# Cross-attention with a routed low-rank feed-forward on one core: output weights split by token halves, prologue orders on VectorE and GpSimd, last batch's low parts and sums on VectorE

## The chip, the core and the metric

The kernel runs on one core of a Trainium2 chip. The metric is the device time of one execution in microseconds (us), the median over several executions. A core has TensorE (PE in the profile: matmuls, with their weight loads listed as PEld), VectorE (DVE), ScalarE (ACT), GpSimd (POOL) and SyncE (SP), which here only issues transfers. Each has its own queue of instructions and works through it in order. They meet at semaphores.

## The reference

Sixteen batches of 128 tokens and 1024 features, all fp32:

```python
x = x + xattn(layernorm(x), ctx)      # C_q = xn @ Wq_d; C_kv = ctx @ Wkv_d
                                      # scores = (C_q @ W_qk per head) . C_kv / 8, softmax over 128 keys
                                      # out = attn @ (C_kv @ Wv_u), 16 heads of 64
n = layernorm(x)
logits = n @ route_w.T                # 8 experts, the best one only
h = n @ A.T                           # rank 16 for each expert
x = x + (one_hot(best) * top_logit * h) @ Bw
```

`Bw` is the output weight that the change touches: 8 experts x 1024 outputs x rank 16.

## The kernel before

Many products are done in fp16 with a value split in two: a high part (the fp32 value rounded to fp16, made on ScalarE, names in `_hi`) and a low part (value minus high part, names in `_lo`). A product is then three fp16 matmuls: high by high, low by high, high by low. The low parts come from VectorE (`g_lo`, `v_lo`, `k_lo`, `q_lo`, `w_lo`) and from GpSimd (`c_lo` of the context, `p_lo` of the probabilities).

The work is a software pipeline over the 16 batches, written out by hand: each engine has a function `iteration(i)` which calls the stages of batches i, i-1, i-2, i-3 and i-4 in a fixed order. No scheduler moves anything. What an engine has in its text in front of an instruction is done in front of it, whatever the data would allow.

The steps of a batch b, with the engine and the line:

- x and ctx are loaded by SyncE (`load_x` L203, `load_c` L211). Where a batch's context goes through a DMA transpose, it is made into `c_hi` (ACT L556) and `c_lo` (POOL L319) first.
- `x_statistics` (DVE L383, L385) waits for x and finds mean and variance; `normal_x` (POOL L296 to L301) makes `xn`; TensorE turns it (`x_transposes` L734), ScalarE takes it out of PSUM as `xT` (L562), and `queries` (PE L756), `q_high`/`q_low` (L568, L404), `keys` (L770 to L772), `k_twice` (`k_f`, L574), `keys_turned` (L779) and `heads` (L790 to L792) follow.
- `maxima` (PE L807), `maximum` (DVE L435, `nmax`), `scores` (PE L840 to L849), the exponentials on ScalarE in four groups of four heads (`p_hi` L608, then `prob` L614), and `p_low` (POOL L326).
- `values` (PE L825), `v_high` (L595), `v_low` (L425); `outputs` (PE L876 to L878), four groups, waiting for each group's `p_lo`; `attention_output` (DVE L446 to L453) divides by the sums; `residual` (POOL L333) adds x in two halves and makes `y_sb`.
- `y_statistics` (DVE L392), `y_variance` (L398), `scale_y` (POOL L310, L312), `y_transposes` (PE L886), `experts` (PE L898), `route` (DVE L463 to L474), `routed_turned` (PE L906), `w_high`/`w_low` (L626, L482), `experts_out` (PE L912 to L916), `result` (DVE L490), `store`.

In the first iterations the weights are prepared between these stages:

- `context_weights` (DVE L497, `wkv_lo`) and `head_weights` (DVE L510, `wqk_lo`) in iteration 0 of VectorE, behind the statistics of batch 1. `q_low(0)` stands behind them, and TensorE's `keys(0)` waits for it.
- `value_weights` (POOL L338) scales `wv_f` in place once both of its halves have landed (issued at L241); ScalarE makes `wv_hi` of it (L646), standing ahead of `g_high(0, 0)` in ScalarE's queue; `value_weights_low` is L342.
- `output_weights`: GpSimd scales and permutes `Bw` into `b_p` (L346), TensorE turns its eight chunks into the two PSUM banks of `O` (L940), ScalarE writes `b_hi` (L668), VectorE writes `b_lo` (L516). `b_hi` and `b_lo` are [128, 1024] fp16 and their column is 8 t + c, with c the chunk (0 to 7) and t the place in it (0 to 127). Half k of before takes the four chunks of bank k:

```python
def b_chunks(b, k):
    return b[:].rearrange("p (t c) -> p c t", c=C)[:, k * HC:(k + 1) * HC, :]
```

It reads PSUM without gaps, and each element that it writes lies 8 elements (16 bytes) from the one before. `outputs(0, 0)`, the first attention product, uses the bank `O` too and waits for `b_ready` 2, both low halves. ScalarE's `b_hi` stands between `exp_high(0, 2)` and `exp_full(0, 2)`.

- `expert_weights`: PE L921 and L926 turn `A` and the routing weights, ACT L655 and L658 take them out, PE L933 makes the means, POOL L351 subtracts them (`ar`).

## Time and profile before

| what | value |
|---|---|
| time, median of 3 runs | 284.11 us (281.97 to 285.33) |
| profiled execution, its own time | 283.76 us |
| its span | 282.0 us |
| granted TensorE clock, mean over the span | 0.976 of full |
| TensorE busy | 256.4 us (91%) |
| VectorE, ScalarE, GpSimd busy | 207.0, 179.3, 201.5 us |

The span is what the profile's rows cover, from the first instruction to the last transfer. The execution's own time is 1.76 us more. All times "at" in this text are us from the span's start. A busy share says nothing yet of the path that sets the end: an engine in order may be idle half of the time and still hold everybody up. For that the profile has a chain of waits, followed back from the last instruction, and timelines of each engine with the idle time ahead of an instruction and what ended it. The ends of matmuls are modelled, and the bars of consecutive matmuls overlap. The granted clock is 1.00 at 2.4 GHz and 0.50 at 1.2 GHz.

### The profile page before, as it was taken

What the parts mean: (1) busy time and instruction counts of PE and PEld (TensorE: products, weight loads), DVE (VectorE), ACT (ScalarE), POOL (GpSimd) and SP (SyncE); (2) the same over time, 40 slices, a digit from 0 to 9 for tenths busy, and PEclk for the clock granted to TensorE, in tenths of its full rate; (3) what the DMA queues carried; (4) which work ended last, traced back from release to release, by engine and by line L of the source; (5) the groups of instructions that cost most, each with busy time, mean ns of one, the idle gap of its engine ahead of it and who ended that gap; (6) DMA issues with size and microseconds to landing.
All of it is one profiled execution on the core that took longest, in us unless ns stands there. A gap on an engine that the chain in (4) does not pass through costs nothing.

```text
span 282.0 us, 8775 instructions
## 1 busy us (share of the span) xinstructions
PE 256.4 (91%) x3300; PEld 205.6 (73%) x3300; DVE 207.0 (73%) x423; ACT 179.3 (64%) x365; POOL 201.5 (71%) x234
## 2 busy tenths in 40 slices
PE   7746929999999999999999999999999999997682
PEld 7644827787878787878878787888787878784550
DVE  2145475778897878787879797979888888687643
ACT  1536783959585867767685858585859495847210
POOL 8167635988879696969696969696978879646630
PEclk9979986999999999999999999999999999999979
DMA  7998003535464738191928272726464554210103
GB/s 241 316 295 84 3 0 80 146 77 153 126 177 116 185 98 205 76 224 77 221 81 188 106 168 95 197 78 186 117 180 120 153 151 114 40 78 0 74 16 135
DMA packets 42361, 36.51 MB, mean 129 GB/s; under 512 B 33608, under 2 KB 35656, under 8 KB 42320
## 3 DMA queue, kind: packets, MB, share of 16 engines
q1 hardware_dynamic: 42320, 35.95, 48.2%
q8 instruction: 27, 0.44, 0.6%
q14 instruction: 14, 0.11, 0.1%
HBM read 19.69 MB, written 8.39 MB: 100 GB/s over the span
## 4 chain that ended last, share of the span: by engine, by line
POOL 46%; issue 35%; PE 7%; DVE 3%; DMA 3%; ACT 2%; SPq 2%; POOLq 0%; DVEq 0%
POOL p_lo L326 22%; POOL c_lo L319 11%; POOL y_sb L333 5%; DMA x_sb<-in_x_dram 3%; POOL ln L299 3%; DVE b_lo L516 2%; SPq L237 1%; POOL ln L296 1%; POOL ln L297 1%; POOL xn L301 1%; POOL ln L310 1%; ACT b_hi L668 1%; POOL ar L351 1%; PE S L933 1%; PE S L898 1%
## 5 line engine op out<-in xcount | busy, mean ns | idle before, releaser
L326 POOL TENSOR_TENSOR p_lo<-prob,p_hi 128x512 f16<-128x512 f32 x64 | 73.5, 1160 | 9.0 <-ACT prob L614 9.0
L333 POOL TENSOR_TENSOR y_sb<-x_sb,o_sb 128x512 f32<-128x512 f32 x32 | 40.4, 1283 | 39.6 <-DVE o_sb L453 39.6
L435 DVE TENSOR_REDUCE nmax<-D 128x8 f32<-128x1024 f32 x32 | 39.1, 1220 | 5.5 <-PE D L807 5.3
L608 ACT ACTIVATE p_hi<-D 128x512 f16<-128x512 f32 x64 | 38.5, 602 | 7.0 <-PE D L849 7.0
L614 ACT ACTIVATE prob<-D 128x512 f32<-128x512 f32 x64 | 39.4, 615 | 0.0
L898 PE MATMUL S<-ar,yT 128*128 128x136 f32 x256 | 37.6, 291 | 0.0
L319 POOL TENSOR_TENSOR c_lo<-c_sb,c_hi 128x1024 f16<-128x1024 f32 x15 | 31.9, 2129 | 3.6 <-ACT c_hi L556 3.6
L898 PEld LDWEIGHTS S<-ar,yT 128*128 128x128 f32 x256 | 31.9, 190 | 3.3 <-issue 0.3
L756 PEld LDWEIGHTS M<-xT,wq 128*128 128x128 f32 x256 | 31.0, 192 | 3.1 <-issue 1.0
L410 DVE TENSOR_TENSOR g_lo<-T,g_hi 128x512 f16<-128x512 f32 x32 | 22.2, 693 | 14.3 <-ACT g_hi L587 14.3
L756 PE MATMUL M<-xT,wq 128*128 128x128 f32 x256 | 31.2, 275 | 0.8 <-ACT xT L562 0.8
L562 ACT ACTIVATE xT<-T 128x512 f32<-128x512 f32 x32 | 19.1, 597 | 19.6 <-PE T L734 19.6
L425 DVE TENSOR_TENSOR v_lo<-T,v_hi 128x512 f16<-128x512 f32 x32 | 22.2, 694 | 11.3 <-ACT v_hi L595 11.2
L490 DVE SCALAR_TENSOR_TENSOR o_out<-T,y_sb 128x512 f32<-128x512 f32 x32 | 22.0, 691 | 11.2 <-PE T L916 11.0
L587 ACT ACTIVATE g_hi<-T 128x512 f16<-128x512 f32 x32 | 19.2, 599 | 13.5 <-PE T L792 13.5
L876 PE MATMUL O<-v_hi,p_hi 128*128 128x65 f16 x224 | 26.2, 197 | 1.2 <-DVE b_lo L516 1.2
L383 DVE BATCH_NORM_STATS2 bn<-x_sb 128x6 f32<-128x512 f32 x32 | 20.5, 682 | 8.8 <-DMA x_sb<-in_x_dram 8.5
L877 PE MATMUL O<-v_lo,p_hi 128*128 128x65 f16 x224 | 26.3, 195 | 0.0
L878 PE MATMUL O<-v_hi,p_lo 128*128 128x65 f16 x224 | 26.2, 195 | 0.0
L886 PE MATMUL T<-ident,y_sb 128*128 128x128 f32 x128 | 20.7, 285 | 4.5 <-POOL y_sb L333 4.5
L791 PE MATMUL T<-q_lo,wqk_hi 128*128 128x128 f16 x128 | 24.2, 225 | 0.0
L792 PE MATMUL T<-q_hi,wqk_lo 128*128 128x128 f16 x128 | 24.2, 225 | 0.0
(123 smaller groups left out, 735.4 us busy)
## 6 DMA issues: line engine op xcount, KB each, us to landing
x_sb<-in_x_dram SPq DMA_DIRECT2D x16, 512.0 KB, 4.1
c_sb<-in_ctx_dram SPq DMA_DIRECT2D x16, 512.0 KB, 4.8
out_dram<-o_out SPq DMA_DIRECT2D x15, 512.0 KB, 2.7
wq<-in_L_xattn_Wq_d_dram SPq DMA_DIRECT2D x1, 512.0 KB, 6.6
wqk_f<-in_L_xattn_W_qk_dram SPq DMA_DIRECT2D x1, 512.0 KB, 8.7
wv_f<-in_L_xattn_Wv_u_dram SPq DMA_DIRECT2D x2, 256.0 KB, 9.1
a_f<-in_L_ffn_A_dram SPq DMA_DIRECT2D x1, 512.0 KB
b_f<-in_L_ffn_Bw_dram SPq DMA_DIRECT2D x1, 512.0 KB, 11.8
```

Source lines behind the costliest of these rows:

```text
L319: nc.gpsimd.tensor_tensor(c_lo[:, b % 2, :], c_sb[:, b % RING, :], c_hi[:, b % 2, :], ALU.subtract).then_inc(clo_ready, 1)
L326: nc.gpsimd.tensor_tensor(p_lo[:, g, :], prob[:, g, :], p_hi[:, g, :], ALU.subtract).then_inc(plo_ready4, 1)
L333: nc.gpsimd.tensor_tensor(y_sb[:, b % RING, half(k)], x_sb[:, b % RING, half(k)], o_sb[:, b % 2, half(k)], ALU.add).then_inc(y_ready2, 1)
L435: nc.vector.tensor_reduce(nmax[:, :, G4 * j:G4 * j + G4], D[:].rearrange("p z (h t) -> p z h t", t=P), AX.X, ALU.max, negate=True).then_in ...
L608: nc.scalar.activation(p_hi[:, g, :], D[:, g % 2, :], ACT.Exp, scale=SOFT).then_inc(exp_ready8, 1)
L614: nc.scalar.activation(prob[:, g, :], D[:, g % 2, :], ACT.Exp, scale=SOFT).then_inc(exp_ready8, 1)
L756: last = nc.tensor.matmul(M[:, 0:P], wq[:, c, :], xT[:, c, :], start=(c == 0), stop=(c == C - 1))
L791: nc.tensor.matmul(g, w[0], q_lo[:], start=False, stop=False)
L876: nc.tensor.matmul(o, hi, v_hi[:, b % 2, h, :], start=True, stop=False)
L877: nc.tensor.matmul(o, hi, v_lo[:, b % 2, h, :], start=False, stop=False)
L878: last = nc.tensor.matmul(o, lo, v_hi[:, b % 2, h, :], start=False, stop=True)
L898: last = nc.tensor.matmul(S[:, 0:HR], yT[:, c, :], ar[:, c, :], start=(c == 0), stop=(c == C - 1))
```

## The change

Four edits, in the order of the diff:

1. `b_chunks` goes, `b_columns` comes. Half k is now the half k of the output columns: it reads from both banks of `O` the elements t = 64 k to 64 k + 63 of all eight chunks, chunk innermost, so that each element read lies 128 fp32 (512 bytes) from the one before, and it writes 512 neighbouring fp16 elements. Since each half needs both banks, ScalarE waits for `b_tr` 2 ahead of both halves, and VectorE for `bhi_ready` 2, where they took half 0 as soon as it was there. The contents of `b_hi` and `b_lo` are the same.
2. GpSimd: `value_weights()` in iteration 1 goes ahead of `normal_x(1)`. `value_weights_low()` stays behind it.
3. VectorE: `x_statistics(1)` moves from iteration 0, ahead of `context_weights`, to iteration 1, behind `q_low(0)`.
4. Batch 15 alone: `p_low` and `residual` are skipped on GpSimd and done by VectorE (`last_p_low`, `last_residual`). The residual follows `attention_output(15)`; groups 0 and 1 of `p_lo` follow `v_low(15, 1)`, groups 2 and 3 follow `y_variance(14)`. The waits and the increments are the same.

```diff
--- before.py
+++ after.py
@@ -189,9 +189,10 @@
 
             return t[:, k * HC:(k + 1) * HC, :]
 
-        def b_chunks(b, k):
-
-            return b[:].rearrange("p (t c) -> p c t", c=C)[:, k * HC:(k + 1) * HC, :]
+        def b_columns(k):
+
+            tokens = slice(k * (P // 2), (k + 1) * (P // 2))
+            return O[:].rearrange("p z (c t) -> p (z c) t", t=P)[:, :, tokens].rearrange("p c t -> p t c")
 
         block = stack.enter_context(nc.Block())
 
@@ -320,14 +321,14 @@
                                             ALU.subtract).then_inc(clo_ready, 1)
 
             def p_low(b, g):
-                if live(b):
+                if live(b) and b < NB - 1:
                     pool.wait_ge(exp_ready8, 8 * b + 2 * g + 2)
                     wait(pool, pv_mm5, 5 * (b - 1) + g + 1 + (g == NG - 1))
                     nc.gpsimd.tensor_tensor(p_lo[:, g, :], prob[:, g, :], p_hi[:, g, :],
                                             ALU.subtract).then_inc(plo_ready4, 1)
 
             def residual(b, k):
-                if live(b):
+                if live(b) and b < NB - 1:
                     pool.wait_ge(o_ready, b + 1)
                     wait(pool, out_ready2, 2 * (b - RING) + k + 1)
                     nc.gpsimd.tensor_tensor(y_sb[:, b % RING, half(k)], x_sb[:, b % RING, half(k)],
@@ -356,12 +357,13 @@
                 residual(i - 3, 1)
                 p_low(i - 2, 0)
                 p_low(i - 2, 1)
+                if i == 1:
+                    value_weights()
                 normal_x(i)
                 p_low(i - 2, 2)
                 scale_y(i - 3)
                 p_low(i - 2, 3)
                 if i == 1:
-                    value_weights()
                     value_weights_low()
                 c_low(i)
                 if i == 1:
@@ -434,6 +436,20 @@
                         wait(dve, nT_mm, b)
                     nc.vector.tensor_reduce(nmax[:, :, G4 * j:G4 * j + G4], D[:].rearrange(
                         "p z (h t) -> p z h t", t=P), AX.X, ALU.max, negate=True).then_inc(max_ready2, 1)
+
+            def last_p_low(g):
+                b = NB - 1
+                dve.wait_ge(exp_ready8, 8 * b + 2 * g + 2)
+                dve.wait_ge(pv_mm5, 5 * (b - 1) + g + 1 + (g == NG - 1))
+                nc.vector.tensor_tensor(p_lo[:, g, :], prob[:, g, :], p_hi[:, g, :],
+                                        ALU.subtract).then_inc(plo_ready4, 1)
+
+            def last_residual(k):
+                b = NB - 1
+                dve.wait_ge(o_ready, b + 1)
+                dve.wait_ge(out_ready2, 2 * (b - RING) + k + 1)
+                nc.vector.tensor_tensor(y_sb[:, b % RING, half(k)], x_sb[:, b % RING, half(k)],
+                                        o_sb[:, b % 2, half(k)], ALU.add).then_inc(y_ready2, 1)
 
             def attention_output(b):
                 if not live(b):
@@ -511,9 +527,10 @@
                                                    ALU.mult, ALU.subtract).then_inc(wqk_ready, 1)
 
             def output_weights():
+                dve.wait_ge(bhi_ready, 2)
                 for k in range(2):
-                    dve.wait_ge(bhi_ready, k + 1)
-                    nc.vector.tensor_tensor(b_chunks(b_lo, k), in_chunks(O[:, k, :]), b_chunks(b_hi, k),
+                    nc.vector.tensor_tensor(b_lo[:, half(k)].rearrange("p (t c) -> p t c", c=C), b_columns(k),
+                                            b_hi[:, half(k)].rearrange("p (t c) -> p t c", c=C),
                                             ALU.subtract).then_inc(b_ready, 1)
 
             def iteration(i):
@@ -523,23 +540,33 @@
                 maximum(i - 2, 1)
                 route(i - 4)
                 attention_output(i - 3)
+                if i - 3 == NB - 1:
+                    last_residual(0)
+                    last_residual(1)
                 v_low(i - 2, 0)
                 if i != 1:
                     x_statistics(i)
                 if i == 0:
                     first_context_low()
-                    x_statistics(1)
                     context_weights()
                     head_weights()
                 v_low(i - 2, 1)
+                if i - 2 == NB - 1:
+                    last_p_low(0)
+                    last_p_low(1)
                 w_low(i - 4)
                 q_low(i - 1)
+                if i == 1:
+                    x_statistics(1)
                 y_statistics(i - 3, 0)
                 y_statistics(i - 3, 1)
                 if i == 2:
                     output_weights()
                 result(i - 4, 0)
                 y_variance(i - 3)
+                if i - 2 == NB - 1:
+                    last_p_low(2)
+                    last_p_low(3)
                 result(i - 4, 1)
                 g_low(i - 1, 0)
 
@@ -663,9 +690,10 @@
                 nc.scalar.activation(ar_mean[:], S[:, 0:HR], ACT.Copy).then_inc(m_ready, 1)
 
             def output_weights():
+                act.wait_ge(b_tr, 2)
                 for k in range(2):
-                    act.wait_ge(b_tr, k + 1)
-                    nc.scalar.activation(b_chunks(b_hi, k), in_chunks(O[:, k, :]), ACT.Copy).then_inc(bhi_ready, 1)
+                    nc.scalar.activation(b_hi[:, half(k)].rearrange("p (t c) -> p t c", c=C), b_columns(k),
+                                         ACT.Copy).then_inc(bhi_ready, 1)
 
             def iteration(i):
                 exp_full(i - 2, 2)
```

The names below are the tiles of the program: `bn` and `mv` the statistics, `wkv_lo`, `wqk_lo`, `q_lo` the low parts of weights and query, `o_sb` the attention output, `y_sb` the sum with x. First VectorE from its first instruction, before:

```order
L383 BN_STATS bn<-x_sb 128x6 x2
L385 BN_AGGR mv<-bn 128x2
L503 TENSOR_TENSOR cT_lo<-T,cT_hi 128x512 x2
L383 BN_STATS bn<-x_sb 128x6 x2
L385 BN_AGGR mv<-bn 128x2
L497 SCALAR_TENSOR_TENSOR wkv_lo<-wkv_f,wkv_hi 128x512
L510 SCALAR_TENSOR_TENSOR wqk_lo<-wqk_f,wqk_hi 128x8x64 x2
L404 TENSOR_TENSOR q_lo<-M,q_hi 128x128
L410 TENSOR_TENSOR g_lo<-T,g_hi 128x512
```

The same place with the change (its lines are counted in the changed file):

```order
L385 BN_STATS bn<-x_sb 128x6 x2
L387 BN_AGGR mv<-bn 128x2
L519 TENSOR_TENSOR cT_lo<-T,cT_hi 128x512 x2
L513 SCALAR_TENSOR_TENSOR wkv_lo<-wkv_f,wkv_hi 128x512
L526 SCALAR_TENSOR_TENSOR wqk_lo<-wqk_f,wqk_hi 128x8x64 x2
L406 TENSOR_TENSOR q_lo<-M,q_hi 128x128
L385 BN_STATS bn<-x_sb 128x6 x2
L387 BN_AGGR mv<-bn 128x2
L412 TENSOR_TENSOR g_lo<-T,g_hi 128x512
```

The statistics of batch 1 moved behind three instructions on weights and `q_lo`. On GpSimd one instruction moved: `wv_f`, here with the change, where before it stood between the second `xn` and `wv_st`:

```order
L302 TENSOR_SCALAR xn<-x_sb,ln 128x1024
L339 TENSOR_SCALAR wv_f<-wv_f 128x1024
L297 TENSOR_SCALAR ln<-mv 128x1
L298 TENSOR_SCALAR ln<-mv 128x1
L300 TENSOR_TENSOR ln<-ln,powers 128x1
L302 TENSOR_SCALAR xn<-x_sb,ln 128x1024
L343 TENSOR_TENSOR wv_st<-wv_f,wv_hi 128x1024
```

It now stands ahead of batch 1's whole normalization. Last, VectorE in the last batch with the change, from the low parts of batch 15's values on (before, the rows of L444 and L451 were not there, and the rest stood in this order):

```order
L427 TENSOR_TENSOR v_lo<-T,v_hi 128x8x64 x2
L444 TENSOR_TENSOR p_lo<-prob,p_hi 128x512 x2
L498 SCALAR_TENSOR_TENSOR w_lo<-S,w_hi 128x128
L394 BN_STATS bn<-y_sb 128x6 x2
L506 SCALAR_TENSOR_TENSOR o_out<-T,y_sb 128x512
L400 BN_AGGR mv<-bn 128x2
L444 TENSOR_TENSOR p_lo<-prob,p_hi 128x512 x2
L506 SCALAR_TENSOR_TENSOR o_out<-T,y_sb 128x512
L479 TENSOR_REDUCE top<-S 128x1
```

And a little further, around the attention output of batch 15:

```order
L462 RECIPROCAL rsum<-M 128x2
L464 RECIPROCAL rsum<-O 128x14
L466 TENSOR_TENSOR o_sb<-M,rsum 128x128
L469 TENSOR_TENSOR o_sb<-O,rsum 128x896
L451 TENSOR_TENSOR y_sb<-x_sb,o_sb 128x512 x2
L498 SCALAR_TENSOR_TENSOR w_lo<-S,w_hi 128x128
```

Six instructions came onto VectorE: four `p_lo` ahead of the routing (`top`) of batch 14, and two `y_sb` behind the attention output of batch 15.

## Rows read from the trace of the kernel before

**Rows 1.** The page: busy time, and the granted clock in 40 slices.
```profile
PE 256.4 (91%) x3300; PEld 205.6 (73%) x3300; DVE 207.0 (73%) x423; ACT 179.3 (64%) x365; POOL 201.5 (71%) x234
...
PEclk9979986999999999999999999999999999999979
```
**Rows 2.** Windows: stretch, us, busy PE, PEld, DVE, ACT, POOL, clock, DMA share, GB/s.
```profile
64.00:79.00 15.00, 15.00 (x211) 12.04 (x207) 12.61 (x27) 10.71 (x23) 11.93 (x13) 1.00 0.55 144
226.00:241.00 15.00, 15.00 (x207) 11.99 (x205) 12.60 (x28) 10.72 (x23) 11.93 (x13) 1.00 0.44 117
```
**Rows 3.** Chain of waits up to 62 us: start, us, what.
```profile
14.11 1.30 DVE bn L383 x2
...
19.21 1.06 POOL wv_f L338
...
20.29 1.06 ACT wv_hi L646
...
22.10 0.40 PE D L807 x8
...
24.13 0.59 PE T L734 x4
...
34.44 2.46 ACT b_hi L668
...
36.92 4.73 DVE b_lo L516 x2
...
41.78 0.21 PE O L876
...
44.41 1.06 ACT c_hi L556
```
**Rows 4.** Line L241, the loads of wv_f: issue, then time to landing.
```profile
L241 SPq DMA_DIRECT2D wv_f<-in_L_xattn_Wv_u_dram x2: 565/592/618, 7.0 to 7.6; - x2
...
DMA to landing us min/median/max: 7.4/9.1/10.7
```
**Rows 5.** Timelines of ACT, DVE and PE: instructions that give prices or times.
```profile
8.66 1.08 ACT L635 ACTIVATE cT_hi<-T 128x512 f16<-128x512 f32 x2 [6.66 <-PE T L742]
16.12 1.29 DVE L510 SCALAR_TENSOR_TENSOR wqk_lo<-wqk_f,wqk_hi 128x512 f16<-128x512 f32 x2
33.74 1.09 PE L940 MATMUL O<-ident,b_p 128*128 128x128 f32 x8
40.28 0.33 PE L779 MATMUL M<-ident,k_f 128*128 128x128 f32 x1 [4.08 <-ACT k_f L574]
46.45 1.22 DVE L435 TENSOR_REDUCE nmax<-D 128x8 f32<-128x1024 f32 x1
```
**Rows 6.** Lines L446 and L448: ns min/median/max, small reads of PSUM.
```profile
L446 DVE RECIPROCAL rsum<-M x16: 161/171/171, 48.9 to 265.2; 128x2 f32<-128x2 f32 x16
...
L448 DVE RECIPROCAL rsum<-O x16: 224/226/227, 49.0 to 265.3; 128x14 f32<-128x14 f32 x16
```
**Rows 7.** Windows around the low clock, columns as in rows 2.
```profile
17.00:20.30 3.30, 2.54 (x37) 2.57 (x38) 0.61 (x2) 0.69 (x3) 3.07 (x3) 0.50 1.11 337
40.90:44.20 3.30, 2.42 (x32) 2.21 (x32) 1.26 (x2) 0.76 (x3) 1.05 (x1) 0.50 0.00 0
269.60:272.90 3.30, 3.30 (x10) 1.76 (x11) 1.37 (x3) 0.60 (x1) 0.03 (x1) 0.50 0.02 5
```
**Rows 8.** Timelines of DVE and POOL in the last batch.
```profile
258.96 3.44 POOL L326 TENSOR_TENSOR p_lo<-prob,p_hi 128x512 f16<-128x512 f32 x3
263.96 0.17 DVE L463 TENSOR_REDUCE top<-S 128x1 f32<-128x8 f32 x1 [1.61 <-PE S L898]
266.93 2.50 POOL L333 TENSOR_TENSOR y_sb<-x_sb,o_sb 128x512 f32<-128x512 f32 x2 [2.50 <-DVE o_sb L453]
```
**Rows 9.** Chain of waits, the end.
```profile
269.49 1.09 PE T L886 x4
270.58 0.43 PE T L912
```

## The prediction

> **What bounds the kernel now.** I read the page first. TensorE is busy 91% of the span and the granted clock is at its upper level except in three short places [rows 1]. Next the windows: in the steady part, from 64 us and still at 226 us, TensorE is busy 15.00 us of 15, each of the others between 10.7 and 12.7 [rows 2]. The diff touches nothing there, since its edits act in iterations 0 to 2 and in batch 15. So the steady part should keep its length, and what is won or lost in the prologue arrives as a shift of all that follows. Then the chain of waits in the prologue [rows 3]: the reader is to see that it goes over wv_f and wv_hi at 19.21 to 21.35, over TensorE from 22.10 to 24.13 + 0.59 = 24.72, and over b_hi and b_lo from 34.44 to 41.65. The last is the largest: TensorE turned the last key at 40.28 after 4.08 us without work [rows 5] and began the attention product at 41.78 [rows 3]. Last the end: GpSimd is released by the attention output of batch 15 and takes 2.50 us for the two sums, 266.93 to 269.43, and the second group of y transposes starts at 269.49 [rows 8, 9].
>
> **Edit 1, the output weights.** Before, the first b_hi took 2.46 us and the two b_lo 4.73 us, so 2.4 us for 512 elements on either engine [rows 3]. A contiguous copy of the same size out of PSUM took 1.08 / 2 = 0.54 us on ScalarE, and a two-input operation on VectorE 1.29 / 2 = 0.65 us [rows 5]. The only thing that sets the slow ones apart is the fp16 write with a step of 16 bytes. The change makes the writes contiguous, but now the fp32 read from PSUM hops 512 bytes. The trace has no large read of this kind. Lower bound: the contiguous prices, 0.54 and 0.65. Upper bound: VectorE's two reciprocals, 14 elements that lie 65 words apart in 226 ns and 2 in 171, are (226 - 171) / 12 = 4.6 ns for each hopping element, or 512 x 4.6 = 2.35 us [rows 6]. That difference is one of 55 ns between two tiny instructions and may be something else than the hop. I take 0.6 on both engines, the contiguous rows being the nearest in size and engine, and keep 2.35 for the range.
>
> The path with 0.6: the eight transposes end at 33.74 + 1.09 = 34.83 [rows 5], and now both halves wait for the last of them, which costs 0.4 us against the start at 34.44. b_hi then ends at 36.0 and b_lo, which also waits for both, at 37.3, against 41.65. The next key is turned 1.2 us after b_hi, as before (36.90 + 2.3 for the second half is 39.2, then 40.28), so at 37.2, and the attention product starts at 37.4 against 41.78: 4.3 us. More follows. Before, TensorE's clock was at its lower level, 0.50, from 40.9 on and it worked 2.42 us of the next 3.30 there [rows 7]. That came behind its 4 us without work, which now shrink to a little over 1. With the clock at 1.00 the 24 matmuls ahead of the next g_hi take half of their time, 1.0 us less, so c_hi starts at about 39.1 instead of 44.41, 5.3 us earlier [rows 3], and nmax of the next batch at 41.0 instead of 46.45 [rows 5], 5.4 earlier. **Term 1: -5.3 us**, with bounds of -6.0 (nothing else late) and +2.6 (2.35 for each of the four: 34.83 + 9.4 = 44.2 against 41.65).
>
> The Trainium skill speaks against this edit ("PSUM — Partial Sum Buffer", section Specifications (TRN2)): PSUM is accessed in lines of 8 bytes, two fp32 values, and an access pattern that isn't contiguous is said to slow down matmuls significantly. If that holds for reads of ScalarE and VectorE too, every element of the new read opens a line of its own, and the sum would move towards its upper bound. No row of this case shows it in a large read; the rival below carries it.
>
> **Edits 2 and 3, the prologue.** x_statistics(1) waits for its data until 14.11 and then takes 1.30 us [rows 3]. Out of the way, the low parts of the weights and q_lo come earlier by that wait and that work, some 2.5 to 3 us, and so do keys(0) and the first heads. But on ScalarE wv_hi stands ahead of g_hi and k_hi. It waits for wv_f, whose second half was issued at 7.6 and, by the longer of the two times, landed 10.7 us later, at 18.3 [rows 4]. GpSimd, now with nothing in front, scales from 18.3 to 19.4 instead of 19.21 to 20.27, so wv_hi, the heads' high parts and the maxima at 22.10 [rows 3] come 0.9 us earlier, and no more. normal_x(1) now starts at 19.4. Before, it had the time from 15.6 (statistics done) to 19.21, 3.6 us at most, so it is done by 23.0; its xn is wanted by TensorE at 24.13 - 0.9 = 23.2: hidden, if barely by this bound. wv_st and c_lo of batch 1 follow it on GpSimd and may be up to 1 us later; what waits for them (values(0, 0) behind nmax, and a DMA transpose wanted 8 us later) stands behind longer waits. Against this gain stands the clock. It was at 0.50 from 17.0 to 20.3 [rows 7], behind TensorE's wait for q_lo. Now that wait is short, and the longer one lies behind the heads, from about 18.5 to 21.2, so the low stretch may come behind it, on the 24.72 - 22.10 = 2.6 us of TensorE work that holds the chain [rows 3]. Half of it at the lower level costs 1.3 us, all of it 2.6. Between 0.9 gained (clock kept) and 1.7 lost (2.6 - 0.9) I take a value nearer to the first, since the rows show the clock falling three times only [rows 1], each time behind more than 2.5 us without work. **Term 2: -0.2 us**, bounds -0.9 and +1.7.
>
> **Edit 4, the last batch.** GpSimd's p_lo take 3.44 / 3 = 1.15 us, its sums 2.50 / 2 = 1.25 [rows 8]; on VectorE each should take 0.65 [rows 5]. The sums now start behind the attention output and end 1.3 us after it instead of 2.6. VectorE pays for it with four p_lo, start to start 4 x 0.6 = 2.4 us, ahead of the routing of batch 14, for which it waited 1.61 us until 263.96 [rows 8]. I put another 0.3 to shorter waits further up, which the p_lo fill as well, so routing starts 0.5 us late, at 264.4. The attention output and the first sum follow at 267.4 instead of 266.93, the sums end at 268.0 and 268.6, and the second y transposes start at 268.6 instead of 269.49, 0.9 us earlier. The last p_lo is done just ahead of the routing, at 263.8; TensorE is at work on the experts of batch 14 until 263.96 (they release the routing, rows 8) and has two more groups to do before it wants the last one, so nothing there is late. w_lo(14) moves behind the two sums, and its reader, the wide matmuls, stands behind the transposes. **Term 3: -1.0 us**, with 0.1 for transposes that run ahead of the clock's fall. The transposes took 1.09 us and each of the six wide matmuls behind them 0.43 [rows 9], at the lower clock of 269.6 to 272.9 [rows 7]. Should the clock not fall, they give 0.5 + 6 x 0.21 = 1.8 us more; if VectorE is later than worked out, the term shrinks to 0. Bounds -2.8 and 0.
>
> **Sum.** -5.3 - 0.2 - 1.0 = -6.5 us. On the profiled execution's own time, 283.76 (span 282.0 and 1.76 around it), that is 277.3. The median of the runs is 284.11, 0.35 more, so 277.6 for a median.
>
> **The rivals.**
> First, the hopping read costs something between: each 0.1 us on the price of a read costs 0.4 us, since four of them stand in a row. At 1.0 to 1.4 us the time is 279.2 to 280.8. For it speaks that some penalty of alternate lines showed on writes; against it, that reads and writes need not be alike and that both engines read PSUM at full rate wherever the trace has a large read.
> Second, the hopping read costs as much as the hopping write, 2.35 us [rows 6]. Then b_lo ends at 44.2, TensorE waits longer, the clock falls as it did, and term 1 is +2.6: 284.11 + 2.6 - 0.2 - 1.0 = 285.5, slower than before. It decides from 34.83 + 4p = 41.65 on, a read price p of 1.7 us. For it: the 55 ns of rows 6 and the rule above. Against: the wide copies.
> Third, the gain is given back on the way. The loop in the steady part could be held by something that does not shift, such as the load of x for batch 3. Against it: SyncE issues that load behind the transpose of c_hi, so it shifts with c_hi by the same 5.3 us, and only the difference to the 5.4 of nmax can be lost to it. A wholesale loss needs another cause that I do not see; a time within 1% would be about 282.5.
> Fourth, edits 2 and 3 lose 1.7 us by the clock: 284.11 - 5.3 + 1.7 - 1.0 = 279.5.
>
> **How the numbers follow.** Forecast (read near full rate, term 2 near nothing): 0.62. First rival 0.13, fourth 0.10, second 0.07, third 0.08. A measurement of this kernel can tell about 1% from no change. Faster by over 1% (under 281.3) are the forecast, the first and the fourth, 0.85. Within 1%: most of the third and second, 0.11. Slower by over 1% (over 287.0) needs the second together with a loss in term 2 or 3: 0.04. Lower end of the range: term 2 at -0.9, term 3 at -2.2, term 1 at -5.6 give 275.4, and the runs of before scatter by 2 us below their median, so 274.6. The upper end takes in the first and the fourth rival, 281.5; what is left out is the second and the third, 15 in 100, and little below.
>
> **What would show it.** In the profile of the changed kernel each b_hi should be near 0.55 us and each b_lo near 0.65; over 1.0 is the first rival, over 1.7 the second. The attention product should begin 4 to 5 us earlier, the clock should not fall in the stretch behind it. wv_f's scaling should start at 18.3; maxima should come near 21.2, and the clock between 20 and 24 us decides the sign of term 2. The period of the steady part should be unchanged; if it moved, the premise of this sum is wrong. At the end the six VectorE operations should be 0.65 us each and the second y transposes start 1.3 us behind the attention output.

## The result and the profile after

The changed kernel takes 275.61 us (median of 5 runs, 273.78 to 281.43); the kernel before took 282.67 us in 5 runs beside it. The ratio is 0.9689, with a 95% interval of 0.963 to 0.9747. So it is faster, by 7.1 us by the medians and by 8.8 by the ratio (0.9689 x 282.67 = 273.9). Ratios in this text are of fast runs alone, those within 1.5% of a kernel's fastest, which leaves out 281.26 and 281.43 us of the change's five, while medians are of all runs. The forecast was 277.6 us, a gain of 6.5. Two later measurements of the same pair gave 7.6 and 6.5 us by the medians, 7.4 and 5.7 by the ratios. All 17 runs of the change have a median of 277.75 us, the 62 runs of before beside the experiments 284.79: a gain of 7.0.

The profiled execution of the changed kernel took 281.43 us (span 279.5): it was the slowest of its five, with 17 us at the lower clock. So its rows serve here for durations and waits, not for its length. First the page of it, busy time and clock:

```profile
PE 258.7 (93%) x3300; PEld 205.8 (74%) x3300; DVE 206.9 (74%) x429; ACT 175.9 (63%) x365; POOL 194.0 (69%) x228
...
PEclk9995799999999999999999999999999999999977
```

PEclk is the granted clock in tenths, in 40 slices of the span. GpSimd gave 7.5 us away, ScalarE 3.4; VectorE, with six operations more, is where it was [rows 1]: what the p_lo and the sums added, the faster b_lo gave back. The clock is low in two places, in the prologue and at the end. The fall at 40.9 us is gone. [rows 7] show 3.3 us of it; in the trace before it lasts 6.8, until 47.7:

```profile
40.90:47.70 6.80, 5.61 (x68) 4.60 (x68) 4.44 (x6) 2.62 (x5) 3.21 (x3) 0.50 0.17 31
```

The groups of the two operations of edit 1 (busy us, mean ns; then the idle time ahead), and below them operations of the same size that read and write without gaps:

```profile
L532 DVE TENSOR_TENSOR b_lo<-O,b_hi 128x512 f16<-128x512 f32 x2 | 1.3, 686 | 2.5 <-ACT b_hi L695 2.5
L695 ACT ACTIVATE b_hi<-O 128x512 f16<-128x512 f32 x2 | 1.1, 594 | 0.4 <-PE O L968 0.4
...
L412 DVE TENSOR_TENSOR g_lo<-T,g_hi 128x512 f16<-128x512 f32 x32 | 22.0, 686 | 14.9 <-ACT g_hi L614 14.9
...
L614 ACT ACTIVATE g_hi<-T 128x512 f16<-128x512 f32 x32 | 19.2, 600 | 11.3 <-PE T L820 11.3
```

The reads that hop 512 bytes run at the price of contiguous ones: 0.59 us against 0.60 on ScalarE and 0.69 against 0.69 on VectorE, where the writes that hopped 16 bytes took 2.46 and 2.37 [rows 3]. Then the chain of waits through the place:

```profile
36.36 1.04 PE O L968 x8
37.45 0.47 issue
37.92 0.59 ACT b_hi L695
...
39.71 0.33 PE M L807
```

and from the timelines of TensorE and ScalarE the key that TensorE waited for and the next context:

```profile
39.71 0.33 PE L807 MATMUL M<-ident,k_f 128*128 128x128 f32 x1 [0.95 <-ACT k_f L601]
41.70 1.05 ACT L583 ACTIVATE c_hi<-c_sb 128x1024 f16<-128x1024 f32 x1
```

Read them against [rows 3, 5]. The wait of 4.08 us is down to 0.95. The b_p transposes end at 36.36 + 1.04 = 37.40. From there to c_hi it was 44.41 - 34.83 = 9.58 us, and is 41.70 - 37.40 = 4.30: 5.3 us less. That is term 1 to the tenth, its lost fall of the clock included. The attention output of batch 0 on VectorE, before and then with the change, shows the same a little further on:

```profile
49.46 1.08 DVE L453 TENSOR_TENSOR o_sb<-O,rsum 128x896 f32<-128x896 f32 x1
```
```profile
46.50 1.08 DVE L469 TENSOR_TENSOR o_sb<-O,rsum 128x896 f32<-128x896 f32 x1
```

From the end of the transposes to the end of this operation it was 50.54 - 34.83 = 15.7 us, and is 47.58 - 37.40 = 10.2: 5.5 us less.

The windows (columns as in [rows 2]) show what the rest of the path did:

```profile
20.90:31.10 10.20, 8.85 (x58) 5.81 (x54) 4.28 (x7) 4.47 (x10) 5.57 (x4) 0.50 0.23 46
...
61.00:76.00 15.00, 15.00 (x211) 12.03 (x207) 12.61 (x27) 10.71 (x24) 11.94 (x13) 1.00 0.54 147
223.00:238.00 15.00, 15.00 (x205) 11.98 (x203) 12.61 (x28) 10.72 (x23) 11.93 (x13) 1.00 0.47 118
```

The steady part is as in [rows 2]. But in the prologue TensorE runs 10.2 us at 0.50, and the window has 58 matmuls. Here is the same window in a kernel without edits 2 and 3 whose execution kept its clock (no_orders, below): 89 matmuls in the same busy time.

```profile
20.90:31.10 10.20, 8.85 (x89) 6.92 (x89) 5.12 (x10) 6.63 (x15) 6.83 (x8) 1.00 0.24 42
```

The path into that window, from the chain and from GpSimd's and TensorE's timelines:

```profile
17.87 1.06 POOL wv_f L339
18.95 1.06 ACT wv_hi L673
...
20.76 0.50 PE D L835 x8
21.26 1.90 PE O L949 x8
```
```profile
17.87 1.05 POOL L339 TENSOR_SCALAR wv_f<-wv_f 128x1024 f32<-128x1024 f32 x1 [9.46 <-DMA wv_f<-in_L_xattn_Wv_u_dram]
```
```profile
20.76 0.50 PE L835 MATMUL D<-k_hi,g_hi 64*128 64x128 f16 x8 [2.75 <-ACT k_hi L608]
```

wv_f is now scaled as soon as it has landed, at 17.87 instead of 19.21, and the maxima follow 2.9 us behind, at 20.76 instead of 22.10, as ever. TensorE waited 2.75 us for them, and it is at the lower clock right behind: the O transposes take 1.90 us.

Last the end, VectorE:

```profile
259.56 1.24 DVE L444 TENSOR_TENSOR p_lo<-prob,p_hi 128x512 f16<-128x512 f32 x2
261.31 0.16 DVE L479 TENSOR_REDUCE top<-S 128x1 f32<-128x8 f32 x1
...
263.11 1.08 DVE L469 TENSOR_TENSOR o_sb<-O,rsum 128x896 f32<-128x896 f32 x1
264.22 1.29 DVE L451 TENSOR_TENSOR y_sb<-x_sb,o_sb 128x512 f32<-128x512 f32 x2
```

Six operations of some 0.65 us from start to start. The sums end at 265.51, 1.3 us behind the attention output, and the wait of 1.61 us ahead of the routing [rows 8] is filled.

### The profile page after: what moved, and what is told of

The parts are those of the page before. It is cut to its first block, busy times and chain, and to the rows that moved or that the text cites. A ratio compares the mean times of both kernels' runs of the same rounds, so it can differ in the third digit from the quotient of the medians.

```text
span 279.5 us, 8775 instructions
## 1 busy us (share of the span) xinstructions
PE 258.7 (93%) x3300; PEld 205.8 (74%) x3300; DVE 206.9 (74%) x429; ACT 175.9 (63%) x365; POOL 194.0 (69%) x228
## 4 chain that ended last, share of the span: by engine, by line
PE 83%; issue 5%; DVE 5%; ACT 3%; POOL 3%; POOLq 0%; ACTq 0%; DVEq 0%
PE S L926 12%; PE M L784 10%; PE T L914 5%; PE T L762 5%; PE D L835 4%; PE D L868 4%; PE T L944 3%; PE T L940 3%; PE T L941 3%; PE D L877 3%; PE T L853 3%; PE D L870 2%; PE D L872 2%; PE T L854 2%; PE O L904 2%
## 5 line engine op out<-in xcount | busy, mean ns | idle before, releaser
L327 POOL TENSOR_TENSOR p_lo<-prob,p_hi 128x512 f16<-128x512 f32 x60 | 69.0, 1162 | 8.6 <-ACT prob L641 8.6
L334 POOL TENSOR_TENSOR y_sb<-x_sb,o_sb 128x512 f32<-128x512 f32 x30 | 37.8, 1285 | 36.9 <-DVE o_sb L469 36.9
L926 PE MATMUL S<-ar,yT 128*128 128x136 f32 x256 | 38.2, 294 | 0.0
L926 PEld LDWEIGHTS S<-ar,yT 128*128 128x128 f32 x256 | 32.6, 194 | 3.3 <-issue 0.3
L412 DVE TENSOR_TENSOR g_lo<-T,g_hi 128x512 f16<-128x512 f32 x32 | 22.0, 686 | 14.9 <-ACT g_hi L614 14.9
L614 ACT ACTIVATE g_hi<-T 128x512 f16<-128x512 f32 x32 | 19.2, 600 | 11.3 <-PE T L820 11.3
L905 PE MATMUL O<-v_lo,p_hi 128*128 128x65 f16 x224 | 25.5, 193 | 0.0
L904 PE MATMUL O<-v_hi,p_hi 128*128 128x65 f16 x224 | 25.5, 194 | 0.0
L906 PE MATMUL O<-v_hi,p_lo 128*128 128x65 f16 x224 | 25.3, 192 | 0.0
L629 ACT ACTIVATE nmaxT<-M 128x128 f16<-128x128 f32 x16 | 4.4, 278 | 29.7 <-PE M L844 29.7
L820 PE MATMUL T<-q_hi,wqk_lo 128*128 128x128 f16 x128 | 23.1, 219 | 0.0
```

Source lines behind the costliest of these rows:

```text
L327: nc.gpsimd.tensor_tensor(p_lo[:, g, :], prob[:, g, :], p_hi[:, g, :], ALU.subtract).then_inc(plo_ready4, 1)
L334: nc.gpsimd.tensor_tensor(y_sb[:, b % RING, half(k)], x_sb[:, b % RING, half(k)], o_sb[:, b % 2, half(k)], ALU.add).then_inc(y_ready2, 1)
L904: nc.tensor.matmul(o, hi, v_hi[:, b % 2, h, :], start=True, stop=False)
L905: nc.tensor.matmul(o, hi, v_lo[:, b % 2, h, :], start=False, stop=False)
L906: last = nc.tensor.matmul(o, lo, v_hi[:, b % 2, h, :], start=False, stop=True)
L926: last = nc.tensor.matmul(S[:, 0:HR], yT[:, c, :], ar[:, c, :], start=(c == 0), stop=(c == C - 1))
```

## The experiments

"Low" is the time that an execution spent at TensorE's lower clock, worked out as 2 x (1 - mean granted clock) x span. Times and low are medians over the runs of each kernel, in us. "Before" is the kernel before, run beside it on the same chip; the chips differ, from 283.55 to 285.42, so a time is best read against its own "before":

```
kernel           edits                        time    before  ratio [95%]              low
again            1 2 3 4                      277.04  284.67  0.974  [0.9686, 0.9794]
whole_again      1 2 3 4                      278.97  285.42  0.9802 [0.9749, 0.9855]
split_only       1                            278.59  284.67  0.9776 [0.9714, 0.9839]  10.3
orders_only      2 3                          285.98  284.67  1.0029 [0.9979, 1.0079]  20.5
last_only        4                            281.80  284.67  0.9911 [0.9868, 0.9955]  13.5
no_orders        1 4                          277.70  283.55  0.9772 [0.9707, 0.9837]  10.5
no_last_plow     1 2 3 4, sums alone          276.46  283.55  0.9682 [0.9616, 0.9748]  10.2
no_last_res      1 2 3 4, p_lo alone          279.55  284.91  0.9732 [0.9629, 0.9835]  13.6
fill20           1 2 3 4 + fill, prologue     277.00  283.55  0.9793 [0.9747, 0.9839]   3.3
before_fill      fill alone                   286.70  283.55  1.0122 [1.0070, 1.0173]  20.5
fill_tail        1 2 3 4 + fill, end          278.33  284.91                           10.5
twice            1 2 3 4, b_hi, b_lo doubled  282.65  284.91                           20.3
early_wv         1 2 3 4 + early loads        274.30  284.91  0.9663 [0.9608, 0.9718]
early_again      the same                     274.94  285.42  0.9676 [0.9632, 0.9721]
early_no_orders  1 4 + early loads            277.60  285.42  0.9763 [0.9694, 0.9832]
all 17 runs of the whole change               277.75                                   10.5
all 12 runs of it with early loads            274.56                                    4.9
all 62 runs of before                         284.79                                   20.4
```

### The parts of the change

The change itself again:

> The whole change once more, to see an execution in which the clock is not low from 20.9 to 31.2 us (it was in the profiled one: low for 10.2 us, span 279.5; three other executions had spans of 271.9 to 273.7). Theory (the terms add up, and which side an execution falls on is decided by TensorE's clock behind its wait at 18.0 to 20.8 us): the times come in two groups, near 274 to 275 and near 281, nothing between, and the granted clock of the second group is lower (0.97 against 0.98 to 0.99). Rival (the late executions come from late loads or something else outside TensorE): times spread evenly, or late ones with a mean clock of 0.98 and more.

The two groups did not come: the six times are 274.93, 276.03, 276.61, 277.48, 278.09 and 282.52 us. They do go with the clock: from 0.988 in the two lowest of them to 0.970 in the highest, with 0.981 and 0.975 between.

Edit 1 alone, in the kernel before:

```diff
-        def b_chunks(b, k):
+        def b_columns(k):
...
-                    nc.scalar.activation(b_chunks(b_hi, k), in_chunks(O[:, k, :]), ACT.Copy).then_inc(bhi_ready, 1)
+                    nc.scalar.activation(b_hi[:, half(k)].rearrange("p (t c) -> p t c", c=C), b_columns(k),
+                                         ACT.Copy).then_inc(bhi_ready, 1)
```

> Edit 1 alone, the output weights. Theory: term 1 of the prediction, 5.3 us: about 277 to 278 where before has 282 to 283, and, since TensorE's wait ahead of the heads stays as it was before, no group of executions near 281 to 284. b_hi 0.55 and b_lo 0.65 us each. Rival A (the split gives more than 5.3 because more than the stall goes): 275 or less. Rival B (the split needs the new orders to show): 280 or more.

Edits 2 and 3 alone:

```diff
+                if i == 1:
+                    value_weights()
                 normal_x(i)
...
                     first_context_low()
-                    x_statistics(1)
...
                 q_low(i - 1)
+                if i == 1:
+                    x_statistics(1)
```

> Edits 2 and 3 alone, both orders in the prologue. Theory: wv_f scaled at 17.9, maxima at 20.8 instead of 22.1, so 1 us is gained where the clock stays up, and 2.5 lost where it is low from 21 on: two groups, 1 below before and 2.5 to 5 above. Rival (the new orders are worth what they free at the head, 2.5 us, in most executions): 280 or less.

Edit 4 alone:

```diff
-                if live(b):
+                if live(b) and b < NB - 1:
```

> Edit 4 alone, the last batch on VectorE. Theory: term 3 of the prediction, 1.0 us less, up to 2.8 where the clock does not fall behind the attention output. Rival (the four p_lo on VectorE cost what the two sums gain, since the routing of batch 14 starts later): within 0.3 us of before.

By the medians edit 1 gives 6.1 us, edits 2 and 3 lose 1.3 (the ratio's interval holds no change), and edit 4 gives 2.9. The sum is 7.7 against 7.6 for the whole on the same chip, so the parts add up within their intervals. Edit 1 carries the change. Edits 2 and 3 alone show neither the two groups of the theory nor the gain of its rival: their twelve runs spread from 282.34 to 289.67. Edit 4 gives more than the 1.0 of the forecast.

Edits 1 and 4 without 2 and 3:

```diff
-                if i == 1:
-                    value_weights()
                 normal_x(i)
...
                     first_context_low()
+                    x_statistics(1)
                     context_weights()
```

> The change without edits 2 and 3 (edits 1 and 4 together). Alone, edit 1 gave 6.1 us on the medians, edit 4 2.9, and edits 2 and 3 lost 1.3. Theory (they add up): 9 us below before, and 1.3 below the whole change. Rival (the orders cost only where the stall on the output weights follows, and gain 0.9 with it gone, as the maxima come 1.3 us earlier in the profile after): 7 us or less below before, slower than the whole change.

It lies 5.9 us below its own before, where the whole change lies 6.5 to 7.6 below its own, and the ratios' intervals overlap: edits 2 and 3 are worth at most about 1 us here, and nothing that can be told from zero. The 9 us that the parts summed to are missed. Its profiled execution had no low clock until 261 us, so it shows term 1 once more without a fall of the clock:

```profile
19.17 0.40 PE L833 MATMUL D<-k_hi,g_hi 64*128 64x128 f16 x8 [2.03 <-ACT k_hi L606]
```
```profile
41.00 1.08 DVE L468 TENSOR_TENSOR o_sb<-O,rsum 128x896 f32<-128x896 f32 x1
```

From the first maxima to the attention output of batch 0 it takes 41.00 - 19.17 = 21.8 us, before 49.46 - 22.10 = 27.4.

### What the wait at b_hi and b_lo costs

Each of the four operations is done twice, the extra result into a spare tile that nobody reads (ScalarE's part; VectorE's is alike, into spare_lo):

```diff
+                    nc.scalar.activation(spare_hi[:, half(k)].rearrange("p (t c) -> p t c", c=C), b_columns(k),
+                                         ACT.Copy)
                     nc.scalar.activation(b_hi[:, half(k)].rearrange("p (t c) -> p t c", c=C), b_columns(k),
```

> The whole change with b_hi and b_lo each made twice, the first time into a spare tile that nobody reads: four more operations in a row, of 0.5, 0.5, 0.6 and 0.6 us from start to start. Theory (the path runs through all four, so each 0.1 us on an operation costs 0.4): b_lo to the next c_hi unchanged, and 2.2 us more than the whole change, which lay 7.6 us below before by the medians and 2.6% by the ratio: about 0.982. Rival (with the long stall gone, TensorE or the loads hold the path and the two operations are hidden): within 0.5 us of the whole change.

It took 282.65 us in the median of 12 runs (before 284.91), where the whole change took 275.6 to 279.0. The operations keep their length, 0.60 and 0.68 us, and from start to start four more of them are 2.2 us. TensorE's two waits in its timeline grew to 1.94 and 1.13 us, and behind them stands a fall of the clock:

```profile
41.93 0.33 PE L814 MATMUL M<-ident,k_f 128*128 128x128 f32 x1 [1.94 <-ACT k_f L606]
43.39 0.19 PE L911 MATMUL O<-v_hi,p_hi 128*128 128x65 f16 x1 [1.13 <-DVE b_lo L537]
```
```profile
43.50:46.90 3.40, 3.40 (x36) 2.75 (x34) 1.17 (x2) 1.41 (x2) 0.10 (x1) 0.50 0.00 0
```

From the first b operation on ScalarE to c_hi it is 45.98 - 38.66 = 7.3 us, with the change alone 41.70 - 37.42 = 4.3: 3.0 us for 2.2 us of operations. So the path does run through all four, and in this trace the wait costs more than its length. By the medians it is 4.7 us (2.3 under before, where the change lies 7.0 under it), at 20.3 us of low time against 10.5. But one of the twelve executions had no low clock at all and took 274.62 us, among the lowest of the change's own, and the other eleven took 279.40 to 285.65. What the added waits cost beyond the 3.0 us of the trace is not shown.

### The last batch taken apart

The p_lo of batch 15 stay on GpSimd, the sums on VectorE:

```diff
-                if live(b) and b < NB - 1:
+                if live(b):
                     pool.wait_ge(exp_ready8, 8 * b + 2 * g + 2)
```

> The whole change, but the four p_lo of batch 15 stay on GpSimd (the two sums are on VectorE). Theory from the prediction's term 3 (the p_lo on VectorE make the routing 0.5 us late): 0.3 to 0.5 us less than the whole change. Rival (the p_lo on VectorE carry most of the 2.9 us that edit 4 gave alone): 1 us or more above the whole change.

The p_lo on VectorE, the sums on GpSimd:

```diff
-                if live(b) and b < NB - 1:
+                if live(b):
                     pool.wait_ge(o_ready, b + 1)
```

> The whole change, but the two sums of batch 15 stay on GpSimd (the four p_lo are on VectorE). Theory (the sums carry edit 4, the p_lo cost the 0.2 us by which batch 15's attention output comes later behind batch 14's: 10.64 against 10.43): 1.2 us above the whole change, a ratio of 0.978 or more. Rival (both halves carry it): within 0.3 us.

The sums carry the edit. By the medians the time is 279.55 without them on VectorE and 276.46 without the p_lo, on different chips; by the ratios, 0.9732 and 0.9682, neither can be told from the whole change (0.978 or more was expected of the first). The traces say it clearly. From the start of the attention output of batch 14 to the last result, with one low stretch of 3.4 us in between, it takes 24.0 us before, 24.2 with the p_lo alone moved, 22.9 with the sums alone moved, and 22.6 to 23.2 with both. In the traces the moved p_lo delay the attention output of batch 15 by 0.2 us (10.64 us behind that of batch 14, otherwise 10.43), where 0.5 was forecast.

Fourteen transposes of the identity into D, which nobody reads, in TensorE's wait for the attention output of batch 15:

```diff
+                if i - 3 == NB - 1:
+                    for n in range(14):
+                        nc.tensor.transpose(D[:, 0, 0:P], ident[:], ident[:])
                 values(i - 2, 1)
```

> The whole change with 14 transposes of the identity into the bank D on TensorE, in its wait for the attention output of batch 15 (1.9 us). From batch 14's attention output to the last result the traces so far took 21.6 us with no low clock there, 22.8 to 23.2 with 3.4 us of it, and 24.5 with 6.8 or 8. Theory (the clock of the last batch is decided by this wait): 21.6 to 22 us there, no low clock ahead of the routing, 1 to 2 us less than the whole change. Rival (it is decided further up or by the waits behind, during the routing): low clock as before, same time.

The fill ran from 256.44 to 258.13, in the wait. From the attention output of batch 14 to the last result it takes 21.6 us here, where the clock stayed up. But it takes 21.6 in the traces of whole_again, twice and fill20 too, where the clock stayed up without a fill at the end. So the trace does not show that the fill kept the clock. Edit 4 gives 0.8 to 1.4 us at an equal clock (24.0 against 22.6 to 23.2; 1.0 was forecast), and a clock that stays up another 1.0 to 1.6 (1.8 forecast). The median of all runs, 278.33, was not lower than the change's, as the theory wanted, though its lowest, 272.09, was.

### Work put into the waits of the prologue

Twenty transposes of the identity into O (unread) ahead of the maxima of batch 0, and thirty into S (unread) in the wait of the kernel before:

```diff
                 heads(i - 1, 1)
+                if i == 1:
+                    for n in range(20):
+                        nc.tensor.transpose(O[:, 0, 0:P], ident[:], ident[:])
```

> The whole change, with 20 transposes of the identity into the bank O on TensorE in its wait from 18 to 20.8 us, whose result nobody reads. Theory (the clock is low from 21 us on because of that wait, and costs 1 to 2.5 us between 21 and 31 us): no low clock there in the profile, the late group of executions (281 to 282.5) is gone, median 1.5 to 2.5 us below that of the whole change. Rival (the clock falls then whatever TensorE does): same low stretches, same time or up to 0.5 us more.

```diff
                 heads(i - 1, 0)
+                if i == 2:
+                    pe.wait_ge(m_ready, 1)
+                    for n in range(30):
+                        nc.tensor.transpose(S[:, 0:P], ident[:], ident[:])
```

> Before, with 30 transposes of the identity into the bank S in TensorE's wait on b_hi, from 36.1 to 40.2 us. Theory (term 1 is 4.3 us of stall and 1 us or more of low clock behind it): no low clock behind 40.9 us in the profile, and 1 to 2 us less than before, with the stall as long as it was. Rival (the clock behind the stall costs nothing, since VectorE and ScalarE hold the path there): within 0.4 us of before.

fill20 took 277.00 us, the same as the change, with less scatter (275.99 to 278.11): the late executions are gone and the low time is 3.3 us in the median instead of 10.5, but there is no gain, and one low stretch of 3.4 us is left at 23.2. So the theory failed in its size, and less time at the lower clock is not by itself less time. Its trace has two losses that make up for it. The fill ends with the maxima at 19.11, 3.85 us behind the start of the scaling instead of 2.9, and VectorE waited for x (below).

before_fill took 286.70, 1.2% more than before, and its theory failed too. The fill was in its place, TensorE's wait on b_hi:

```profile
37.85 3.44 PE L973 MATMUL S<-ident 128*128 128x128 f32 x30
42.18 0.33 PE L779 MATMUL M<-ident,k_f 128*128 128x128 f32 x1 [0.88 <-ACT k_f L574]
43.67 0.19 PE L876 MATMUL O<-v_hi,p_hi 128*128 128x65 f16 x1 [1.16 <-DVE b_lo L516]
```
```profile
43.90:47.30 3.40, 3.31 (x34) 2.51 (x30) 1.21 (x2) 1.60 (x3) 0.02 (x1) 0.50 0.00 0
```

The clock fell all the same, at 43.90, for 3.4 us instead of 6.8, and from the end of the b_p transposes to the attention output of batch 0 it still took 15.6 us. So half of the low time there went and the stretch is 0.1 us shorter: in it the operations of ScalarE and VectorE set the length.

In fill20's trace VectorE waited for x in the first periods:

```profile
46.14 1.29 DVE L385 BATCH_NORM_STATS2 bn<-x_sb 128x6 f32<-128x512 f32 x2 [1.93 <-DMA x_sb<-in_x_dram]
```

From one attention output to the next, its first period is 15.33 us, where the change has 14.0 to 14.1, and two later ones are 15.49 and 15.09 instead of 14.77. The same happens without any fill, in the traces of last_only (the group's idle column has 12.2 us, against 8.8 before and 6.0 in `again`) and orders_only:

```profile
L383 DVE BATCH_NORM_STATS2 bn<-x_sb 128x6 f32<-128x512 f32 x32 | 20.5, 683 | 12.2 <-DMA x_sb<-in_x_dram 12.1
```

In the trace of last_only, whose row this is, a period is 15.88 us where VectorE waited 1.83 us for x, and 15.30 where it waited 1.26. Waits of up to 0.7 us leave the period at 14.77. So the third rival's mechanism is real, but it comes with the execution and not with the change: it stands in 5 of the 14 traces with the ordinary loads (these three, no_last_plow's and before_fill's), in none of the three of the change itself. With the early loads (below) it stands in two of three: VectorE waited 1.37 and 1.60 us for x in early_again and early_no_orders, and their first periods are 14.9 and 15.0 us.

### Earlier loads

The whole change, and wv_f is loaded ahead of x and ctx of batch 1; c_hi(1) moves on ScalarE behind the heads' high parts, so that it doesn't hold them up:

```diff
-            load_x(1)
-            load_c(1)
             for t in range(2):
                 sp.dma_start(wv_f[t * L:(t + 1) * L, :], w_v).then_inc(wv_in, 16)
+            load_x(1)
+            load_c(1)
...
-                if i == 0:
-                    c_high(1)
...
+                    c_high(1)
                     expert_weights()
                     value_weights_high()
```

> The whole change with the loads of wv_f issued ahead of x and context of batch 1, and c_hi(1) on ScalarE behind the heads' high parts. In all ten traces the first maxima start 2.9 us behind the start of wv_f's scaling, whatever the order on GpSimd, and in the orders of before that scaling waited for its data too in two of four. Theory (the landing of wv_f sets the start of the maxima, so edits 2 and 3 could gain little): scaling from 15 us or earlier, maxima at 18 or earlier, 1 to 2 us less than the whole change. Rival (x and context of batch 1, now later, take the place of wv_f): the same or slower.

Then the same again, beside it without edits 2 and 3, and beside the change itself, on one chip:

> The whole change with early loads once more, beside the kernel without edits 2 and 3 and beside the change itself, on one chip. Theory, that the early loads take away a wait of 3 us in the prologue and the low clock behind it: 274.3 within 1 us, less than 5 us at the lower clock in the trace, and 2 to 3 us under the change on the same chip. Rival, that the first figure was a lucky set of runs: the difference to the change under 1 us.

> Edits 1 and 4 with the early loads of wv_f and the later c_hi of batch 1, but with the old orders on VectorE and GpSimd (edits 2 and 3 undone). Theory of the prediction, that wv_f's landing is what kept edits 2 and 3 from giving more than 0.9 us: with the data early, GpSimd's old order makes wv_f wait for the statistics of batch 1 and their normalization, its scaling starts at 16 to 17.5 us instead of 12.4, the maxima come at 19.5 to 20.5 instead of 17.98, and the median is 1.5 to 2.5 us above that of the whole change with early loads. Rival, that the two orders are worth nothing even then, since TensorE or the low clock fills the time: medians within 0.7 us.

> The whole change on the same chip as the two kernels with early loads. Theory, that the size forecast (6.5 us) left out part of the time that the lower clock cost before: the median 6.5 to 8.5 us under the kernel before on this chip, with a scatter of several us that goes with the time at the lower clock. Rival, that the forecast's size was right and the larger figures came from the draw of the runs: 5.5 to 6.5 us.

The early loads give 4.0 us on the same chip (278.97 to 274.94), more than the 1 to 2 expected at first, and half of the low time goes with them (10.5 to 4.9 us in the median; the trace of early_again has 6.6, where less than 5 was expected). And now edits 2 and 3 are worth 2.7 us (277.60 to 274.94), a little over the 1.5 to 2.5 expected. The whole change itself came out 6.45 us under before by the medians and 5.7 by the ratio. The theory wanted 6.5 to 8.5, so this run speaks for its rival, that the forecast's size was right and the larger figures came from the draw of the runs. GpSimd's timeline in early_again, then in early_no_orders:

```profile
13.63 1.20 POOL L339 TENSOR_SCALAR wv_f<-wv_f 128x1024 f32<-128x1024 f32 x1 [5.24 <-DMA wv_f<-in_L_xattn_Wv_u_dram]
16.32 0.19 POOL L297 TENSOR_SCALAR ln<-mv 128x1 f32<-128x1 f32 x1 [1.49 <-DVE mv L387]
16.59 0.19 POOL L298 TENSOR_SCALAR ln<-mv 128x1 f32<-128x1 f32 x1
16.74 0.56 POOL L300 TENSOR_TENSOR ln<-ln,powers 128x1 f32<-128x1 f32 x1
```
```profile
15.93 0.54 POOL L297 TENSOR_SCALAR ln<-mv 128x1 f32<-128x1 f32 x1 [7.54 <-DVE mv L386]
16.55 0.52 POOL L298 TENSOR_SCALAR ln<-mv 128x1 f32<-128x1 f32 x1
17.03 1.00 POOL L300 TENSOR_TENSOR ln<-ln,powers 128x1 f32<-128x1 f32 x1
18.14 1.19 POOL L302 TENSOR_SCALAR xn<-x_sb,ln 128x1024 f32<-128x1024 f32 x1
19.41 1.04 POOL L339 TENSOR_SCALAR wv_f<-wv_f 128x1024 f32<-128x1024 f32 x1
```

With the old order wv_f lies ready and waits for the normalization of batch 1, which waits for an x(1) that now comes later: 19.41 (expected 16 to 17.5) against 13.63. Part of the 2.7 is therefore made by the early loads themselves. The maxima come at 22.30 against 17.14. With edits 1 to 4 and the early loads the medians are 274.3 and 274.94 us, the lowest of all kernels here.

## Why the prediction was right or wrong

**Edit 1, the price of a read.** "I take 0.6": right, 0.59 and 0.69. The first and second rivals fall with it, and with them the rule of the Trainium skill ("PSUM — Partial Sum Buffer", section Specifications (TRN2)), taken as one for reads of ScalarE and VectorE. It speaks of matmuls, and their access wasn't tried here. The 4.6 ns for each hopping element of the upper bound [rows 6] was no price of a hop: 512 such elements took 0.69 us on VectorE, 1.3 ns each. The path behind it was right too. From the end of the b_p transposes to the end of the attention output of batch 0 it takes 15.6 to 15.8 us in the four traces without the edit, and 10.2 in all twelve with it (twice aside, with 13.5), whatever the clock did elsewhere: 5.5 us, and 6.1 by the median of edit 1 alone. The fall of the clock in this place stands in all four traces without the edit and in none of the twelve, so its cost lies within the 5.5.

**Edits 2 and 3.** The mechanism of "0.9 us earlier, and no more", that wv_f lands late, was right. The maxima follow the scaling by 2.9 us in every trace but fill20's and the two of the change with early loads, and once the data is early the two edits count. The size was not. The landing, put at 18.3 from one execution, is no constant: the scaling starts between 15.0 and 18.2 us in the nine traces with the new orders, and between 16.3 and 19.2 in the five with the old ones, on average 16.5 and 17.6. In split_only's trace even the old order waited for the data:

```profile
16.70 1.05 POOL L339 TENSOR_SCALAR wv_f<-wv_f 128x1024 f32<-128x1024 f32 x1 [0.22 <-DMA wv_f<-in_L_xattn_Wv_u_dram]
```

The clock's part, "the low stretch may come behind it", came true in all three traces of the whole change (20.9 to 31.1 us in two, 21.2 to 28.0 in the third); I had given it little weight, from [rows 1, 7]. It stands in seven of the eight traces with the new orders, the ordinary loads and no fill ahead of the maxima, and in two of the five with the old orders, split_only's and before_fill's. So it does not need edits 2 and 3; whether they make it likelier, as the fourth rival had it, stays open. Its cost is well measured. From the first maxima to the end of the b_p transposes it takes 12.7 to 12.9 us where the clock stays up, 15.1 with 6.8 us at the lower clock (`again`), and 16.3 to 16.7 with 10.2. So a fall of 10.2 us costs up to 4.0, where my bound was 2.6 and my value less than one.

**Edit 4.** About 1 us at an equal clock, as forecast; p_lo costs 0.2 instead of 0.5. Alone it measured 2.9 by the medians, and the ratio's interval reaches from 1.3 to 3.8 us. I had the clock's 1.8 in its bound but not in its value, and the low time did fall with it (20.4 to 13.5 us in the median); how much of the 2.9 is clock and how much is scatter isn't shown.

**The sum and the range.** Forecast 6.5; measured 7.1, 7.6 and 6.5 by the medians, 8.8, 7.4 and 5.7 by the ratios. The median of 275.61 lies in the range; by the ratio the time is 273.9, below the range's end of 274.6. The step that failed is term 2, sized from one execution. Its value was -0.2. Its lower bound was -0.9, because wv_f was taken to land at 18.3, and its upper one +1.7, because a fall of the clock behind the maxima was taken to cost 2.6 us at most. What the runs showed in its place: with the new orders and the ordinary loads the maxima start at 17.9 to 21.1 us, 1.0 to 4.2 ahead of the 22.10 of the trace before, and the fall costs up to 4.0. In the three traces of the whole change the maxima start 1.3, 2.5 and 2.3 us earlier and the fall costs 3.9, 2.4 and 4.0. The two misses pull against each other, so that the value stayed near what was measured. That is luck, and the range took in neither in full. The execution of fill_tail's trace has no fall from its maxima on to the end, and its span of 270.3 us lies 11.7 under the 282.0 of the trace before: 3.9 of it up to the first maxima, 5.4 from there to the attention output of batch 0, 2.6 behind that of batch 15, and 0.2 lost between.

The lower end failed by its own working too: the bounds of the terms gave 275.4, and the 2 us of scatter would have made it 273.4, but only 0.8 of them were taken in. And the draw had its part: three of the first five runs took 273.78 to 275.61 us, of the twelve later runs of the same kernel only one took less than 276 (274.93), and all 17 together have 277.75, within 0.2 us of the forecast.

I also took the low time of one execution, 2 x (1 - 0.976) x 282.0 = 13.5 us, as the kernel's habit. Sixty-two executions have 20.4 in the median, the whole change 10.5. Of these 10 us 6.8 are the fall that goes with edit 1, of which the sum looked at 3.3. A line through the executions gives 0.29 us of time for each low us before and 0.45 with the change, but that is a correlation over executions that differ in more than the clock, and fill20 had 7 low us less than the change at the same time. How the 7.0 us divide into path and clock stays open.

**The premises.** The steady period held where x came in time (14.77 us before and after), and the load of x(3), the third rival's example, was no loss in any trace of the change.

## What to carry to other kernels

Where a permuted copy must hop on one side, try it with the hop on the fp32 read from PSUM and the fp16 written without gaps: here, with a step of 512 bytes in place of one of 16, that took the operations from 2.4 us to 0.6. Before an instruction is moved ahead in a queue, look at when its data lands: the move was worth nothing measurable until the load had been moved too; then it was worth 2.7 us, and moving the loads, with the move in place, 4.0. Take bounds for a landing and for a wait of TensorE from many executions: both the landing of one load and the time at the lower clock behind a wait differed by several us from one execution to the next.

## What was not expected of the hardware

- An fp16 write into SBUF with a step of 16 bytes takes 2.4 us for 512 elements on ScalarE and on VectorE alike, 4.7 ns each; the read from PSUM with a step of 512 bytes costs nothing over a contiguous one (0.59 against 0.60 us, 0.69 against 0.69). The first agrees with the Trainium skill ("SBUF — State Buffer", section Door 1: The DMA port swizzle), by which each access to a new line of 16 bytes pays.
- One kernel's executions differ by 10 to 34 us in their time at the lower clock (62 of before), and their times by 8 us. With early loads the twelve executions have 3 to 13 us and their times differ by 3.
- GpSimd's small operations on the statistics take 0.54, 0.52 and 1.00 us in early_no_orders and 0.19, 0.19 and 0.56 in early_again, the same lines. In the first, VectorE was making wkv_lo and wqk_lo, with two inputs in SBUF, from 15.77 to 17.6; in the second they were done at 13.9. VectorE's timeline in the first, then in the second:

```profile
16.33 1.29 DVE L525 SCALAR_TENSOR_TENSOR wqk_lo<-wqk_f,wqk_hi 128x512 f16<-128x512 f32 x2
```
```profile
12.63 1.29 DVE L526 SCALAR_TENSOR_TENSOR wqk_lo<-wqk_f,wqk_hi 128x512 f16<-128x512 f32 x2 [2.25 <-ACT wqk_hi L668]
```

That agrees with the Trainium skill ("SBUF — State Buffer", section Who interferes with whom): such an operation contends with GpSimd's reads.
- VectorE waits 0.9 to 1.9 us for the same 512 KB of x in single periods of some executions, and such a period takes 0.2 to 1.3 us more. What delays the loads was not tried.
